# Fused cross-attention and FFN: V's first tile moved behind the scores, and the order of V's splits and the takes rearranged

**Profiler page.** How to read it: one execution, slowest core, us unless ns; L and a number is a source line. 1 busy time by engine, 2 the same in 40 slices (tenths; PEclk the granted TensorE clock), 3 DMA queues, 4 the chain that set the end, 5 groups by cost and what they waited for, 6 DMA issues and landing times.

```text
span 1777.9 us, 28924 instructions
## 1 busy us (share of the span) xinstructions
PE 1760.7 (99%) x8944; PEld 1499.5 (84%) x8944; DVE 1357.0 (76%) x2742; ACT 792.7 (45%) x1410; POOL 1132.3 (64%) x1197
## 2 busy tenths in 40 slices
PE   9999999999999999999999999999999999999999
PEld 7788888888888888888888888888888888888888
DVE  7777777777777777877777777778777777877765
ACT  5544444444443444444444434443444444444432
POOL 3766666666665666666666656666666666566664
PEclk9999999999999999999999999999999999999999
DMA  7255444554455554444545545445545454454432
GB/s 244 60 131 104 105 122 120 122 127 94 116 122 122 130 100 107 119 122 121 124 90 124 122 120 132 95 110 122 121 122 120 94 123 122 120 134 95 108 82 72
DMA packets 843450, 206.22 MB, mean 116 GB/s; under 512 B 790862, under 2 KB 791118, under 8 KB 843364
## 3 DMA queue, kind: packets, MB, share of 16 engines
q1 hardware_dynamic: 843364, 204.94, 49.5%
HBM read 73.75 MB, written 33.55 MB: 60 GB/s over the span
## 4 chain that ended last, share of the span: by engine, by line
PE 83%; DVE 7%; ACT 6%; issue 4%; DVEq 0%; ACTq 0%
PE bank_gv L1103 10%; PE bank_gv L1102 10%; PE bank_gv L1101 10%; PE bank_af L1101 7%; PE bank_af L1102 7%; PE bank_af L1103 7%; PE bank_s L1102 6%; PE bank_s L1101 6%; PE bank_s L1103 6%; PE bank_s L1118 5%; PE bank_s L1120 4%; PE bank_s L1121 4%; ACT xnT_hi L499 3%; DVE row L963 3%; ACT v_hi L466 2%
## 5 line engine op out<-in xcount | busy, mean ns | idle before, releaser
L452 ACT ACTIVATE row<-x_sb,offset,rstd 128x512 f32<-128x512 f32 x128 | 104.1, 814 | 287.7 <-POOL offset L651 287.7
L1101 PE MATMUL bank_gv<-xnT_hi,m_hi 128*128 128x512 f32 x512 | 199.4, 389 | 1.6 <-DVE gT_lo L946 1.6
L1101 PE MATMUL bank_gv<-wv_hi,ctx_hi 128*128 128x512 f32 x512 | 199.6, 390 | 1.2 <-DVE v_lo L758 0.9
L1101 PE MATMUL bank_af<-v_hi,gT_hi 128*128 128x512 f32 x512 | 199.9, 390 | 0.6 <-DVE v_lo L758 0.6
L1102 PE MATMUL bank_af<-v_lo,gT_hi 128*128 128x512 f32 x512 | 199.6, 390 | 0.0
L1101 PE MATMUL bank_s<-ctx_hi,gT_hi 128*128 128x512 f32 x512 | 199.3, 389 | 0.0
L1103 PE MATMUL bank_af<-v_hi,gT_lo 128*128 128x512 f32 x512 | 199.2, 389 | 0.0
L1103 PE MATMUL bank_gv<-wv_hi,ctx_lo 128*128 128x512 f32 x512 | 199.2, 389 | 0.0
L1103 PE MATMUL bank_gv<-xnT_hi,m_lo 128*128 128x512 f32 x512 | 199.2, 389 | 0.0
L1102 PE MATMUL bank_gv<-wv_lo,ctx_hi 128*128 128x512 f32 x512 | 199.2, 389 | 0.0
L1102 PE MATMUL bank_gv<-xnT_lo,m_hi 128*128 128x512 f32 x512 | 199.2, 389 | 0.0
(11 more groups left out here) (171 smaller groups left out, 4811.8 us busy)
## 6 DMA issues: line engine op xcount, KB each, us to landing
x_sb<-in_x SPq DMA_DIRECT2D x128, 256.0 KB, 3.3
ctx_raw<-in_ctxT SPq DMA_DIRECT2D x32, 1024.0 KB, 5.6
out<-x_sb SPq DMA_DIRECT2D x127, 256.0 KB, 2.3
xnT_lo<-xn_blocks SPq DMA_DIRECT2D x496, 64.0 KB, 2.1
x1T_lo<-rows_blocks SPq DMA_DIRECT2D x496, 64.0 KB, 2.1
gT_lo<-rows_blocks SPq DMA_DIRECT2D x496, 64.0 KB, 2.1
x_sb<-in_wq SPq DMA_DIRECT2D x4, 256.0 KB, 4.4
x_sb<-in_wk SPq DMA_DIRECT2D x4, 256.0 KB, 4.7
```

The lines of the kernel that those rows point to most:

```text
L452: act.activation(row[:, j % 2, :], x_sb[:, slot, j, :], ACT.Identity, bias=offset1[:, j:j + 1], scale=rstd1[:, j:j + 1]).then_inc(xn1_set, 1)
L1101: pe.matmul(bank_[:, :], l_hi, r_hi, start=(c == 0), stop=False)
```

**Timings so far.**

| | before |
|---|---|
| median of 3 runs | 1780.49 us (1780.45 to 1780.78) |
| the profiled execution | 1780.0 us, span 1777.9 us |
| PE (TensorE matmul) busy | 1760.7 us, 99% |
| DVE (VectorE) busy | 1357.0 us, 76% |
| POOL (GpSimd) busy | 1132.3 us, 64% |
| ACT (ScalarE) busy | 792.7 us, 45% |
| granted TensorE clock | full speed |

**Task.**

```python
def reference(x, ctx, Wq, bq, Wk, bk, Wv, bv, W, b, lora_down, lora_up, down_aux, up_aux):
    xn = layernorm(x)
    q, k, v = xn @ Wq.T + bq, ctx @ Wk.T + bk, ctx @ Wv.T + bv
    x = x + softmax(q @ k.T) @ v                      # no scaling of the scores
    w = W + up_aux @ (lora_up @ (lora_down @ down_aux))
    return x + layernorm(x) @ w.T + b
```

**Patch.** TensorE's order becomes G, scores, four V tiles, FFN, output. In ScalarE's list the high part of V's tile 0 moves from before the probabilities to behind them, and those of tiles 2 and 3 move ahead of the high parts of xn (tile 2 also ahead of S4). VectorE's low part 0 of V moves behind the last maximum, its first dot goes between V's low parts 2 and 3, ahead of the first take, and its second goes between the first and the second take. In the first batch the dots, the splits of Wv and of P and the maxima change places too, and V's first tile waits for Wv by chunks.

```diff
@@ -510,9 +510,9 @@
                     act.activation(bq_rows, bq_rows, ACT.Identity, accum_out=bqbk[:, :]).then_inc(g_bias_set, 1)
                     act.wait_ge(t_done, 2)
                     act.activation(t_out, bank_t_out[0:STACK, :], ACT.Identity).then_inc(t_hi_set, 1)
+                hi_of_g(1)
+                if first:
                     hi_of_wv(0)
-                hi_of_g(1)
-                if first:
                     hi_of_wv(1)
                     hi_of_wv(2)
                     hi_of_wv(3)
@@ -521,7 +521,6 @@
                 if not last:
                     for j in range(NT):
                         norm_of_x(b + 1, next_slot, j)
-                hi_of_v(0)
                 probabilities(0)
                 if not first:
                     hi_of_quarter(A11)
@@ -538,6 +537,7 @@
                 if first:
                     first_hi_of_p(0)
                 probabilities(3)
+                hi_of_v(0)
                 hi_of_v(1)
                 if first:
                     first_hi_of_p(1)
@@ -549,17 +549,18 @@
                     hi_of_sum(S1, whole_S1, SUM_S1)
                     hi_of_sum(S2, whole_S2, SUM_S2)
                     hi_of_sum(S3, whole_S3, SUM_S3)
+                if first:
+                    first_hi_of_p(2)
+                hi_of_v(2)
+                if first:
+                    first_hi_of_p(3)
+                else:
                     hi_of_sum(S4, whole_S4, SUM_S4)
+                hi_of_v(3)
                 if not last:
                     for c in range(NT):
                         hi_of_xn(c)
-                hi_of_v(2)
-                if first:
-                    first_hi_of_p(2)
-                hi_of_v(3)
-                if first:
-                    first_hi_of_p(3)
-                else:
+                if not first:
 
                     act.wait_ge(f_done, of_ffn(b - 1, FROM_S1))
                     for c in range(NT):
@@ -908,25 +909,25 @@
                         dot_of_x(b + 1, next_slot, j)
 
                 if first:
-                    first_lo_of_p(1)
+                    first_lo_of_p(2)
                 lo_of_v(b, 2)
-                if first:
-                    first_lo_of_p(2)
-                lo_of_v(b, 3)
                 if first:
                     first_lo_of_p(3)
                 for j in range(NT):
                     inverse_sum(b, j)
+                if not first:
+
+                    dve.wait_ge(x1T_lo_set, of_ffn(b - 1, LO_S1))
+                    dot_of_next(0)
+                lo_of_v(b, 3)
                 if first:
 
                     dve.wait_ge(wt_sum, 4)
                 else:
                     take(b - 1, past_slot, bank_u, 0, 0, FROM_A11)
-                    dot_of_next(0)
-                    take(b - 1, past_slot, bank_a12, 0, 0, FROM_A12, TOOK_A11)
-
                     dve.wait_ge(x1T_lo_set, of_ffn(b - 1, LO_S2))
                     dot_of_next(1)
+                    take(b - 1, past_slot, bank_a12, 0, 0, FROM_A12, TOOK_A11)
                     take(b - 1, past_slot, bank_u, 0, 1, FROM_S2)
                     dot_of_next(2)
                     take(b - 1, past_slot, bank_s14, 1, 1, FROM_S1)
@@ -1001,58 +1002,65 @@
                     stats_of_next(0)
                 else:
                     dot_of_x(b, slot, 2)
-                    dot_of_x(b, slot, 3)
+                lo_of_g(1)
+                if first:
+                    lo_of_t()
                     lo_of_wv(0)
-                lo_of_g(1)
-                if first:
-                    lo_of_t()
-                    lo_of_wv(1)
                 else:
                     stats_of_next(1)
                     stats_of_next(2)
                     stats_of_next(3)
                 lo_of_g(2)
                 if first:
+                    lo_of_wv(1)
                     lo_of_wv(2)
                     lo_of_wv(3)
+                    dot_of_x(b, slot, 3)
                     for j in range(NT):
                         stats_of_next(j)
                 means_of_next()
                 lo_of_g(3)
                 if first:
                     wf_sums()
-                for j in range(NT):
-                    turn_next(j)
-                maximum(0)
-                lo_of_v(b, 0)
+                turn_next(0)
+                turn_next(1)
+                if first:
+                    maximum(0)
+                turn_next(2)
+                turn_next(3)
+                if not first:
+                    maximum(0)
                 maximum(1)
                 if not first:
                     turn_p(b, 0)
                     sum_of_x1(whole_S1, full(A21[1]), ALU.add, full(A22[1]))
-                else:
-                    dot_of_x(1, next_slot, 0)
-                    dot_of_x(1, next_slot, 1)
                 maximum(2)
                 if not first:
                     turn_p(b, 1)
                     sum_of_x1(whole_S2, whole_S1, ALU.subtract, full(A11[1]), SUM_S1)
                 else:
-                    dot_of_x(1, next_slot, 2)
-                    dot_of_x(1, next_slot, 3)
-                    first_lo_of_p(0)
+                    dot_of_x(1, next_slot, 0)
                 maximum(3)
                 if not first:
                     turn_p(b, 2)
                     turn_p(b, 3)
+                    lo_of_v(b, 0)
 
                     dve.wait_ge(p_turned, count(b - 1, 2))
                     sum_of_x1(whole_S3, full(A11[1]), ALU.subtract, full(A21[1]))
                 else:
+                    first_lo_of_p(0)
+                    dot_of_x(1, next_slot, 1)
+                    lo_of_v(b, 0)
+                lo_of_v(b, 1)
+                if first:
+                    first_lo_of_p(1)
+                    dot_of_x(1, next_slot, 2)
+                    dot_of_x(1, next_slot, 3)
                     lo_of_wf(W11, 0, 0, 1)
                     lo_of_wf(W21, 1, 0, 2)
                     lo_of_wf(W22, 1, 1, 3)
-                lo_of_v(b, 1)
-                if not first:
+                else:
                     dve.wait_ge(p_turned, count(b - 1, 3))
                     sum_of_x1(whole_S4, full(A12[1]), ALU.subtract, whole_S2, SUM_S2)
 
@@ -1208,18 +1216,21 @@
                             lambda c: (xnT_hi[:, c, :], xnT_lo[:, c, :]), g_done, chunk if j == 0 else None)
 
                 def v(j):
-                    if j == 0:
-                        pe.wait_ge(ctx_lo_set, count(b, NT - 1))
-                        if first:
-                            pe.wait_ge(wv_lo_set, NT)
                     if j < 2:
                         pe.wait_ge(g_lo_set, count(b, j + 2))
                     else:
                         pe.wait_ge(v_lo_set, count(b, j - 2))
+
+                    def wv_chunk(c):
+                        pe.wait_ge(wv_lo_set, c + 1)
+
                     product(bank_gv[j % 2], lambda c: (ctx_hi[:, c, tile(j)], ctx_lo[:, c, tile(j)]),
-                            lambda c: (wv_hi[:, c, :], wv_lo[:, c, :]), v_done)
+                            lambda c: (wv_hi[:, c, :], wv_lo[:, c, :]), v_done,
+                            wv_chunk if first and j == 0 else None)
 
                 def scores(j):
+                    if j == 0:
+                        pe.wait_ge(ctx_lo_set, count(b, NT - 1))
                     if first and j >= 2:
                         pe.wait_ge(wf_sum, j + 1)
                     elif not first:
@@ -1259,15 +1270,14 @@
                     for c in range(NT):
                         pe.matmul(bank_wf[c][:, :], t_in[:, tile(c)], t_out, start=True, stop=True
                                   ).then_inc(wf_done, 1)
-                v(0)
                 for j in range(NT):
                     scores(j)
                     if first and j >= 2:
                         first_pT(j - 2)
-                for j in range(1, NT):
+                for j in range(NT):
                     v(j)
-                    if first and j < 3:
-                        first_pT(j + 1)
+                    if first and j < 2:
+                        first_pT(j + 2)
                 if not first:
                     ffn(b - 1)
                 for j in range(NT):
```

More of the change, by code:

```diff
@@ L512, in step @@
                     act.activation(t_out, bank_t_out[0:STACK, :], ACT.Identity).then_inc(t_hi_set, 1)
-                    hi_of_wv(0)
                 hi_of_g(1)
                 if first:
+                    hi_of_wv(0)
                     hi_of_wv(1)
@@ L1003, in first_part @@
                     dot_of_x(b, slot, 2)
-                    dot_of_x(b, slot, 3)
-                    lo_of_wv(0)
                 lo_of_g(1)
@@ L1008, in first_part @@
                     lo_of_t()
-                    lo_of_wv(1)
+                    lo_of_wv(0)
                 else:
```

**After the run.** Run time went down by 0.6%.

| | before | after |
|---|---|---|
| median | 1780.47 us (4 runs) | 1770.08 us (4 runs, 1769.04 to 1770.37) |
| ratio | | 0.994, 95% interval 0.9923 to 0.9958 |
| span of the profiled execution | 1777.9 us | 1768.4 us |
| TensorE busy | 1760.7 us | 1753.6 us |
| VectorE busy | 1357.0 us | 1418.0 us |

The kernel became 10.4 us faster (0.6%). The forecast was 1758 us with a range up to 1769 us, so the gain is a little under half of what was expected.

A forecast was written before the change was run, and what follows sets the result against it. TensorE, busy 99% of the span, was taken to bound the kernel, so only its gaps, the first batch and new waits could move the time: 1780.5 - 25 + 2 = 1757.5 us, predicted as 1758 us, range 1752 to 1769.

The forecast's parts named there:

- The gain of a batch, 0.8 us from the gaps ahead of S2 and S3: Middle batch's FFN part: 10.86 us against 10.1 us for 84 unhindered products; an earlier VectorE take recovers about 0.8 us.
- Times 31 batches, 25 us: All batches but one: the 0.8 us gained in each of 31 batches was to give 25 us.
- The scores can follow G directly in each steady batch, with 0.4 us to spare: Scores' fourth chunk: G's low part 3 ready about 1.6 us after G, while three chunks cover about 2.0 us.
- The first batch costs 2 us net: First batch: a charge of 2 us net, with the mended order of G's tiles already counted.
- The wait for G's last low part: First batch, ahead of the scores' fourth chunk: low part starts at 42.40 us, behind statistics; V's first tile no longer covers it.
- The other way it could have gone: Every batch: the 0.4 us margin between G and scores fails by a microsecond, about 1787 us; chance of slower 0.04.

**Why the prediction was half right: the takes were, the loop's jump and the first batch were not.**

The main cause of the gain is that VectorE frees the FFN's PSUM bank in time. In a steady batch TensorE used to stand still until VectorE had moved the first FFN product out of PSUM (the first `take`), because VectorE still had V's low parts 2 and 3 to make; with V's splits and the takes reordered, a batch takes 53.62 us where it took 54.40 us. With this reordering alone (first batch and TensorE's order as before) the kernel took 1762.2 us; with TensorE's order alone (first batch as before) it took 1780.6 us, no different from before. The main cause of what was missing is the first batch (8.7 us longer where 2 us were charged) and the jump of VectorE's loop (5.0 us in eight batches); with the first batch in its old order the changed kernel took 1761.3 us, and with VectorE's loop written out 1764.4 us, against 1770.1 us. Of the 5.6 us between the last two, 0.8 us are a shorter first batch and not the loop.

Step by step:

- **The gain of a batch, 0.8 us from the gaps ahead of S2 and S3: right.** It measured 0.78 us, in the FFN part, which went from 10.86 to 10.07 us.
- **Times 31 batches, 25 us: wrong.** TensorE had waited for the take in 30 batches (the last one takes 69.36 us from its G to the end, before and after). Of these 30, 8 got only 0.16 us. VectorE's loop covers three batches, and its jump back lies between S4's sum and V's low part 2. There VectorE stood still for 1.8 to 2.05 us with nothing to wait for. In the kernel before this standstill was covered by a longer wait for ScalarE's high part of V (3.3 us idle at that point in each batch, with a jump or without). The change took that wait away and the jump became visible: the first take came late again, TensorE waited 0.33 us and the batch lost 0.62 us. 22 x 0.78 + 8 x 0.16 = 18.4 us. The Trainium skill, "Runtime: NRT & Kernel Launch", section "Instruction fetch mechanics", says that a taken branch to a target outside the fetched pages stops an engine until that page is fetched; the trace agrees, with 2.05 us of issue at the jump and none in its place when the loop is written out. It does not show that the time goes into fetching.
- **The scores can follow G directly in each steady batch, with 0.4 us to spare: right.** In the third batch G's last low part starts at 150.87 us and takes 0.75 us, and the scores' fourth chunk starts at 151.99 us. In no batch after the first did TensorE wait there, and TensorE's order alone cost nothing. (The end of G that this was worked out from, 903.48 us, stands at 903.45 us in the trace; nothing hangs on it.)
- **The first batch costs 2 us net: wrong, it cost 8.7 us.** The 2 us had no working behind them. The wait for G's last low part was named, and measured 4.2 us. Two things were left out. The first is a second wait of 4.4 us ahead of the first output: VectorE made the low parts of the FFN's weights ahead of V's low parts 2 and 3, and the change had moved these three to a time when GpSimd worked too: they took 5.1 us, and 1.9 us in the kernel before. Moved to an idle place ahead of V's low part 0 they took 1.9 us again, and the kernel 1763.3 us, 6.8 us less. The second is the clock: behind each of the two waits TensorE ran for some microseconds at its lower level (1.2 GHz), with products 0.42 us apart in place of 0.23 us. By count, 27 products in 8.46 us and 43 in 12.36 us are 2.3 and 2.6 us more than at full speed. Together 4.2 + 4.4 + 2.3 + 2.6 = 13.5 us; against them stand 3.5 us of waits that the first batch had before, and the slow restarts behind those, which are gone.
- **The first wait could be cured by making G's last low part sooner: this was expected later, of an experiment, and did not hold.** With that low part and the weights' sums put ahead of the next x's statistics, TensorE waited 7.2 us for the probabilities and the kernel took 1772.9 us. The next x's statistics head a chain that the probabilities need as well. An order that satisfies both was not tried.
- **The other way it could have gone, TensorE waiting for G's last low part in every batch and 1787 us, did not happen.**

**What to carry to other kernels.**

When a reordering removes a wait from an engine, look at what that wait was covering on it: a loop's jump of 2 us costs nothing inside an idle stretch of 3 us, and shows as soon as the stretch is gone. Put the jump where the engine has to be idle anyway, or write the loop out. Treat the first batch as a kernel of its own: its lists hold one-time work, and an idle stretch of TensorE of over 4 us was paid for a second time, by the lower clock behind it.

**What the runs showed of the hardware.**

- A jump back in VectorE's loop over three batches left the engine idle for 1.76 to 2.05 us in its eight occurrences, recorded as issue. With the loop written out these idle times were gone, and so were 5.0 us of the eight batches (8 x 0.62 us).
- VectorE's operations with two inputs in SBUF slowed down beside GpSimd's: three splits of 128x512 took 5.11 us while GpSimd was busy throughout, and 1.89 us while it was idle. The Trainium skill, "SBUF — State Buffer", section "SBUF: two separate sides", says that such an operation and one of GpSimd that reads SBUF hold a shared port pair in turn, and the other waits; the trace agrees.
- Behind waits of TensorE of 4.2, 4.4 and 7.2 us the granted clock was lower (0.72, 0.77 and 0.67 on average over the 8 to 12 us behind them). It had fallen within the wait: 0.50 from 41.20 to 43.20 us, with TensorE idle. The price of the same wait differed from kernel to kernel: with the loop written out, the first batch took 59.79 us in place of 60.63 us. The gaps of 1.6 us and less in the first batch of the kernel before left it at 1.00.
